# k bias and weight sums on ScalarE, rounding slab loads begun by ScalarE, projections parted anew over the steps

**Profiler page.** The page is one execution under the profiler, slowest core; times in us unless marked ns, Lnnn a source line. Parts: engine busy times, 40 slices in busy tenths (PEclk is TensorE's granted clock), DMA queues, the critical chain, the costliest instruction groups (busy, mean ns, idle before and its releaser), DMA issues.

```text
span 2269.5 us, 39763 instructions; the slowest of 8 cores (2245.5 to 2269.5 us)
## 1 busy us (share of the span) xinstructions
PE 2062.1 (91%) x12226; PEld 1068.8 (47%) x12226; DVE 1661.0 (73%) x2856; ACT 624.5 (28%) x1272; POOL 441.4 (19%) x574
## 2 busy tenths in 40 slices
PE   6588889988988857989999999999999999999998
PEld 5256555555655523434444444444444444444443
DVE  3687888887877786768966857857857857818855
ACT  3255445444454433334201101101201102101100
POOL 0133333324555454132000000000000000000001
PEclk9799999999999977999999999999999999999999
DMA  9999989985999897696453533434434433422322
GB/s 284 220 243 204 206 197 233 207 210 124 224 210 201 224 272 234 211 293 203 127 178 118 158 115 131 148 112 139 140 112 139 142 112 103 153 75 94 131 75 112
DMA packets 254381, 386.52 MB, mean 170 GB/s; under 512 B 177024, under 2 KB 189696, under 8 KB 239616
## 3 DMA queue, kind: packets, MB, share of 16 engines
q1 hardware_dynamic: 224928, 310.96, 49.5%
q10 hardware_dynamic: 28224, 62.99, 8.2%
q0 software_dynamic: 1024, 10.03, 3.1%
HBM read 290.13 MB, written 70.25 MB: 159 GB/s over the span
## 4 chain that ended last, share of the span: by engine, by line
PE 69%; DMA 9%; DVE 7%; DVEq 7%; issue 4%; ACT 1%; SPq 1%; POOL 0%; ACTq 0%; POOLq 0%
PE ps L935 34%; PE ps L980 17%; PE ps L628 6%; DMA PT<-P 4%; PE ps L800 3%; DVEq L1069 2%; PE ps L637 2%; DVEq L1193 1%; DMA localT<-localQ 1%; DVE ps L1067 1%; PE ps L1007 1%; PE ps L998 1%; DVE pm L1485 1%; DMA stage<-tq 1%; DVEq L1082 1%
## 5 line engine op out<-in xcount | busy, mean ns | idle before, releaser
L935 PE MATMUL ps<-xqT,ring 128*128 128x512 bf16 x4096 | 894.4, 381 | 28.4 <-DMA xqT<-xqTM 15.2
L935 PEld LDWEIGHTS ps<-xqT,ring 128*128 128x128 fp8e4 x4096 | 401.2, 98 | 518.9 <-issue 43.9
L1790 ACT ACTIVATE sg<-ps,mcols 128x512 f32<-128x512 f32 x256 | 176.2, 688 | 1041.4 <-PE ps L935 970.6
L980 PE MATMUL ps<-ring,q 128*128 128x512 fp8e4 x1792 | 390.2, 379 | 0.0
L1445 DVE TENSOR_TENSOR inner<-sg,ps 128x512 f32<-128x512 f32 x256 | 174.8, 683 | 162.2 <-PE ps L935 158.1
L980 PEld LDWEIGHTS ps<-ring,q 128*128 128x128 bf16 x1792 | 175.4, 98 | 208.3
L1617 ACT ACTIVATE P<-ps,nmax 128x128 bf16<-128x128 f32 x512 | 146.7, 373 | 335.5 <-DVE nmax L1070 304.2
L1485 DVE TENSOR_REDUCE pm<-inner 128x512 f32<-128x2048 f32 (+2 forms) x57 | 205.4, 3603 | 2.7 <-DVE inner L1445 2.4
L1412 DVE TENSOR_TENSOR qt<-inner,sxbc 128x512 f32<-128x512 f32 x256 | 174.9, 683 | 4.1 <-issue 0.5
L1425 DVE TENSOR_SCALAR q<-qt 128x512 bf16<-128x512 f32 x256 | 108.9, 426 | 89.1 <-PE ps L980 89.0
L1907 POOL TENSOR_TENSOR ors<-omv,cols 128x1 f32<-128x1 f32 x32 | 11.8, 370 | 776.5 <-DVE omv L1545 776.5
(11 more groups left out here) (153 smaller groups left out, 2268.8 us busy)
## 6 DMA issues: line engine op xcount, KB each, us to landing
ring<-tape SPq DMA_DIRECT2D x96, 1024.0 KB, 5.2
slab<-tff SPq DMA_DIRECT2D x160, 512.0 KB, 5.6
res<-xin SPq DMA_DIRECT2D x32, 512.0 KB, 6.2
y1d<-res SPq DMA_DIRECT2D x32, 512.0 KB, 6.7
ys<-y1d SPq DMA_DIRECT2D x32, 512.0 KB, 7.3
y1nd<-ys ACTq DMA_DIRECT2D x32, 512.0 KB, 2.9
dslab<-tff ACTq DMA_DIRECT2D x32, 512.0 KB, 10.3
yb<-y1nd SPq DMA_DIRECT2D x32, 512.0 KB, 7.0
```

What stands on the lines that cost most here:

```text
L935: mm = e.matmul(pf(bs + og % 4), seg[:, ((og % 8) * 8 + k) * 128:((og % 8) * 8 + k + 1) * 128], xqT(i)[:, k * 512:(k + 1) * 512], start=(k ...
L980: mm = e.matmul(pf(bk + t), A("q2")[:, kk * 512 + t * 128:kk * 512 + (t + 1) * 128], seg[:, (kk % 16) * 512:(kk % 16 + 1) * 512], start=(k ...
L1790: e.activation(A("sg")[:, (c % 2) * 512:(c % 2 + 1) * 512], pf(bank_s(i) + (2 * c) % 4), AF.Silu, scale=A("mcols")[:, 0:1]).then_inc(sm["a ...
```

**Old kernel.**

| | us |
|---|---|
| time, median of 3 runs (lowest, highest) | 2271.95 (2269.88, 2273.77) |
| profiled execution, its own time | 2271.1 |
| its span, slowest core | 2269.5 |
| TensorE / DVE / ScalarE / GpSimd busy | 2062.1 / 1661.0 / 624.5 / 441.4 |

**Task.**

```python
qkv = x @ qkv_w + qkv_b                      # 16 heads of 64
local = windowed_softmax_attention(q, k, v)  # window 128, blocks of 256
pooled = x.mean over chunks of 32 tokens     # 64 latents a sequence
lat_out = softmax_attention(x @ rq_w, rk(pooled), rv(pooled))
remote = lat_out @ rout_w
gate = sigmoid(local @ gl_w + remote @ gr_w)
mixed = gate * local + (1 - gate) * remote
x = layernorm(x + mixed @ out_w + out_b)

scale = 1 / clip(mean(abs(w)))               # one for each of gate, up, down
wq = clip(round(w * scale), -1, 1) / scale   # rounding of 3 x 4M weights
xq = round(x * 127 / max(abs(x))) ...        # 8-bit rounding per token
x = layernorm(x + bitlinear(silu(bitlinear(x, w_gate)) * bitlinear(x, w_up), w_down))
```

**Change tried.** The bias add of k moves from DVE to ScalarE for all units. All absolute sums of the weights run on ScalarE. The q and k projections are parted over the steps anew, the pooling on DVE moves from step 0 to step 1 and the latent exponential from step 4 to step 5, and the sums fall on other steps. In the rounding, a slab's next load is issued by ScalarE right behind the store of the chunk that leaves it; SP issues only the loads of the sums and the first four of the rounding.

```diff
-FILL = [[("o", 2, -2), ("o", 3, -2), ("q", 0, 1), ("at", 0, -1)],
-        [("lpv", 0, -1), ("q", 1, 1), ("q", 2, 1), ("q", 3, 1)],
-        [("r", 0, -1), ("r", 1, -1), ("r", 2, -1), ("r", 3, -1), ("rkv", 0, 0), ("k", 0, 1)],
-        [("ls", 0, 0), ("rq", 0, 1), ("k", 1, 1)],
-        [("g", 0, -1), ("g", 1, -1), ("g", 2, -1), ("g", 3, -1), ("k", 2, 1), ("k", 3, 1)],
-        [("v", 0, 1), ("v", 1, 1)],
+FILL = [[("o", 2, -2), ("o", 3, -2), ("at", 0, -1)],
+        [("lpv", 0, -1), ("q", 0, 1), ("q", 1, 1), ("q", 2, 1)],
+        [("r", 0, -1), ("r", 1, -1), ("r", 2, -1), ("r", 3, -1), ("rkv", 0, 0), ("q", 3, 1)],
+        [("ls", 0, 0), ("rq", 0, 1), ("k", 0, 1)],
+        [("g", 0, -1), ("g", 1, -1), ("g", 2, -1), ("g", 3, -1), ("k", 1, 1), ("k", 2, 1)],
+        [("k", 3, 1), ("v", 0, 1), ("v", 1, 1)],
         [("v", 2, 1), ("v", 3, 1)],
         [("o", 0, -1), ("o", 1, -1)]]
...
 def p1_done(s):
     if s < P1_1:
         return 2 * max(s - P1_0, 0)
-    return min(2 * (P1_1 - P1_0) + 5 * (s - P1_1) // 4, NCH)
+    v, j = divmod(s - P1_1, 8)
+    return min(2 * (P1_1 - P1_0) + 10 * v + (0, 1, 2, 3, 4, 4, 6, 8)[j], NCH)
...
 s_chunk (SP):
-            if m >= NCH:
-                e.wait_ge(sm["a_p2"], m - NCH + 1)
-            elif m % 4 == 0:
-                e.wait_ge(sm["v_p1"], m // 4 + 1)
-            else:
-                e.wait_ge(sm["a_p1"], m // 4 * 3 + m % 4)
+            e.wait_ge(sm["a_p1"], m + 1)
...
 sync_attention:
-                for k in p1_chunks(s - 1) if s < P2_0 else p2_chunks(s - 2):
-                    if n < NCH + NGU:
-                        s_chunk(e, n)
-                        n += 1
+                for k in p1_chunks(s - 1):
+                    s_chunk(e, n)
+                    n += 1
...
-    def v_k(e, u, i):
-        e.wait_ge(sm["t_k"], 4 * u + i + 1)
-        e.tensor_tensor(...kT of 2 head pairs..., ALU.add).then_inc(sm["v_k"], 1)
-    def v_p1(e, k):
-        e.tensor_reduce(A("acc")[:, k:k + 1], ...slab..., AX.X,
-                        ALU.add, apply_absolute_value=True).then_inc(sm["v_p1"], 1)
...
 vector_attention:
-                if j == 0:
-                    if now and v >= 1:
-                        v_pool(e, v)
+                if j == 1 and now and v >= 1:
+                    v_pool(e, v)
...
 a_tape (ScalarE):
         e.dma_start(out=tape8[:, k * 512:(k + 1) * 512],
                     in_=slab8w[:, (k % 4) * 512:(k % 4 + 1) * 512]).then_inc(
                         sm["tw%d" % (k % 4)], 16)
+        if k + 4 < NGU:
+            e.dma_start(out=A("slab")[:, (k % 4) * 1024:(k % 4 + 1) * 1024],
+                        in_=hv["tff"][:, (k + 4) * 1024:(k + 5) * 1024]).then_inc(
+                            sm["ch%d" % (k % 4)], 16)
...
 scalar_attention:
-                if j == 0:
-                    if new:
-                        a_q(e, v + 1, 0)
-                    if old:
-                        a_at(e, v - 1)
-                if j == 1 and new:
-                    for i in range(1, 4):
-                        a_q(e, v + 1, i)
-                if j == 4 and now:
-                    a_lexp(e, v)
+                if j == 0 and old:
+                    a_at(e, v - 1)
+                if j == 1 and new:
+                    for i in range(3):
+                        a_q(e, v + 1, i)
+                if j == 2 and new:
+                    a_q(e, v + 1, 3)
+                if j == 3 and new:
+                    a_k(e, v + 1, 0)
+                if j == 4 and new:
+                    a_k(e, v + 1, 1)
+                    a_k(e, v + 1, 2)
+                if j == 5:
+                    if new:
+                        a_k(e, v + 1, 3)
+                    if now:
+                        a_lexp(e, v)
                 for k in p1_chunks(s):
-                    if k % 4 != 0:
-                        a_p1(e, k)
+                    a_p1(e, k)
```

**Forecast.** TensorE was taken to carry the span, idling in the attention half; 2272 - 10 (fillings) - 3 (rkv and bank waits) - 2 (loads) = 2257 us, set at 2259 for give-back through ScalarE, range 2245 to 2275.

**Outcome.** The edit cost 0.54% of the run time.

The changed kernel is slower: 2286.25 us against 2272.15 us, medians of 20 runs each, taken together; the ratio is 1.0054, 95% interval 1.0030 to 1.0078. (In some executions of either kernel one die runs at a lower clock and the time is several per cent longer; all ratios here leave those out, the medians do not.) The profiled execution took 2289.0 us, its span is 2287.5 us.

What follows compares the result with a forecast made beforehand.

Steps and rivals of the forecast that it cites:

- The step that failed: Rounding, 500 to 920 us: transposes of P leave SP's slab-load queue, reloads begin about a step later; 2 us gained on balance.
- The strongest way to the other side: Rounding: ScalarE blocks on slab loads, delaying exponentials and masks half a microsecond in 55 steps; 2284 us; slower had 0.16.
- The sums' stage: Attention half, 140 to 500 us: more even fillings gain 10 us over 14 units, fewer rkv and bank waits 3 us.
- The expected give-back through ScalarE: ScalarE's k copies (40 to 45 us) and sums (26 us) precede exponentials in more steps; forecast raised from 2257 to 2259.
- The wait of the rkv matmuls for DVE's hr: Attention half, 140 to 500 us: 9.3 us; half of rkv and bank waits may go with pooling off step 0, 3 us.
- The part behind step 127: The feed-forward half, after the attention steps: claimed untouched by the change, with no term in the sum.

**Why the prediction was wrong.**

The prediction was 2259 us, faster, in a range of 2245 to 2275; the kernel came out at 2286.25 us against 2272.15, slower by 0.54% (0.30 to 0.78%).

**The main cause** is where the slab loads of the rounding are queued. In the changed kernel ScalarE issues these 512 KB loads, so they run on its queue beside the DMA transposes that SP issues. With the loads alone put back on SP and all the rest of the change kept, the kernel took 2249.45 us against 2270.21, 0.86% faster than before. With the loads alone moved to ScalarE in the kernel before, it took 2305.26 us, 1.67% slower. In steps 80 to 127, the rounding, the mean of the cores was 303.5 and 335.5 us in these two (the second from the slowest of its four executions), against 305.0 before and 325.9 in the changed kernel. Of the 20.4 us that TensorE waited longer in the rounding of the changed kernel than with the loads back on SP (82.3 against 61.9), 13.9 us are waits for the transpose of local, the attention's output.

**The step that failed** was the one on these loads. It said that the transposes of P stand behind slab loads in SP's queue, that moving the loads frees them, that starting them later costs some of it, and that 2 us are gained on balance; no row was given for the 2 us. Measured by putting the loads back on SP, the step lost 22 us in the rounding and 6 us behind it. Half of its premise holds: in the kernel before 305 of the 376 transposes of P in the rounding began with a slab load in flight, and landed after 5.9 us on the mean, the others after 4.1. But moving the loads did not free them. All of P's transposes landed after 5.5 us on the mean before, 6.8 us in the changed kernel and 6.3 us with the loads back on SP; local's, which the prediction did not look at, after 5.5, 8.2 and 5.9 us. The longest transpose of local between 560 and 840 us went from 9.2 to 16.5 us (mean of the cores), its median from 5.4 to 8.4 us, and TensorE's wait for it in the rounding from 9.6 to 29.2 us. In the four kernels with the loads on SP that wait was 9 to 15 us and the longest landing 8.5 to 9.6 us; in the four with the loads on ScalarE 25 to 29 us and 15.2 to 16.9 us, with nothing between.

The Trainium skill, on its page "DMA: Bandwidth & Descriptors", section "Issuing engines are not separate DMA queues", says that DMAs begun by different engines run on the same 16 DMA engines and interleave, and that a second issuer saves only issue time. The traces agree on the shared engines: ScalarE's queue took 42.4% of the 16 DMA engines' time between 560 and 840 us on the slowest core of the changed kernel, SP's, with the transposes, 44.2%; before the shares were 9.3% and 78.8%. That the sharing isn't neutral here is what the landing times of local's transposes add. The Trainium skill's same page, section "Queues, rings and completion order", has each DMA engine alternate between queues packet by packet, which would let the slab's packets in between those of a transpose that stood ahead of them in one queue. No run here shows single packets, so this stays the likeliest mechanism and not a shown one.

**The strongest way to the other side** was named, with 2284 us, near the measured time, but for another reason, so the nearness is luck: ScalarE in order, and reloads a step late, holding back exponentials and masks. In the changed kernel TensorE waited less for exponentials in the rounding than before, 24.1 against 36.8 us. Two more runs take that reason apart. Issued a step late on SP's queue, the loads raised GpSimd's wait for slabs from the changed kernel's 77.5 to 112.2 us, and the kernel took 2258.21 us, 0.5% faster than before. There a wait of the named kind does show, at a smaller size: TensorE's wait for exponentials was 32.4 us against 23.2 with the loads in time, and the stage 13 us longer (316.4 against 303.5). Issued a step earlier on ScalarE's queue, the loads cut GpSimd's wait for slabs to 20.8 us, but the kernel took 2284.54 us; here the wait for exponentials rose to 33.2 us, so part of that loss may come from the earlier place in ScalarE's order. ScalarE's issuing as such is not it either: with the loads on SP and 128 tiny loads issued by ScalarE instead, 73 us of issuing in the stage, the kernel took 2246.42 us, as fast as without them. With the stores handed to SP and only the loads left on ScalarE, it took 2285.92 us.

**The sums' stage** was forecast the right way and too small. 13 us were counted for it, for more even fillings and for the waits that the moved pooling would end; steps 16 to 72 went from 335.5 to 316.1 us. On the mean of the cores TensorE's wait for ScalarE's exponentials there fell from 16.4 to 0.8 us. That it came from DVE's long part of the chain and uneven fillings fits this, but how the 19 us divide among k, the sums and the parting was not tried. The expected give-back through ScalarE, which now does k (40.0 us from 140 to 680 us) and all sums (89.1 us against 64.4; 20 sums of 1073 ns make 21.5 us more, the prediction had 26), didn't show in this stage. The wait of the rkv matmuls for DVE's hr, of which half was to go, stayed at 9.3 us; what went was the wait for the bank of the output projection, 3.3 us.

**The part behind step 127** was held to be untouched. It took 1401.4 us before and 1408.5 after, 1408.6 to 1409.5 in the other three kernels with the loads on ScalarE, and 1400.1 to 1404.0 with them on SP. TensorE's wait for the transpose of local behind step 127 grew from 1.7 to 6.2 us on the mean of the cores, so over half of the 7 us is the same cost in the last steps.

What stays open: why the transposes suffer. It is not SP's time for issuing them: for those of P and local that was 93 us in the stage before and 103 us after, 97 us with the loads early on ScalarE and the loss as large. The runs don't tell whether DMA engines that alternate between queues or something else that the two queues share is behind it.

**What to carry to other kernels.**

A bulk load moved to another engine's queue isn't moved out of the way of what it stood beside, and short transfers that compute waits for can land later than when both shared one queue: local's transposes that began beside a slab load took 5.5 us with both on SP's queue and 8.3 us with the loads on ScalarE's. Before such a move, look in the trace at which transfers the compute waits for, and price them all; the costly one here was not the one that the prediction named. And a long wait of an engine off the critical path (GpSimd's 112.2 us for slabs in a kernel faster than before) says little without the wait at TensorE that it causes.

**What the runs showed of the hardware.**

Two things had not been expected. The longest landing of a transpose of local nearly doubled, from 9.2 to 16.5 us, while the bytes moved by the kernel stayed the same, 386.52 MB in both. And SP's time for issuing the transposes hardly told of it: P's took 1.54 us each on the mean before and 1.52 us after, local's 1.7 and 2.6 us, once 8.33 us; with the loads early on ScalarE's queue local's issue took 1.95 us on the mean, and 128 loads of 1 KB on that queue left it at 1.7 us.
